# Expert biases of the slot tiles: from four bias products per tile to columns added by ScalarE's GELU in four parts

## The diff under test

Once per batch, four products with 15 columns each (one column per slot tile) give the biases of all tiles. They go to the last 60 columns of the first tile's PSUM bank, and one ScalarE copy scales them by 1/256 and puts them in SBUF, in room that the batch's byte masks no longer need. The bias products of every tile go. The GELU of 128x512 becomes four of 128x128, each with its own bias column. PE's first "up" of a batch waits for the copy of the biases.

```diff
+        _bias_room = m_key8[:].rearrange("p c k -> p (c k)")[:, 0:2 * CH * SLOT_TILES * 4].bitcast(F32)
+        tile_bias = [_bias_room[:, i * CH * SLOT_TILES:(i + 1) * CH * SLOT_TILES] for i in range(2)]
+        def tile_bias_bank(m):
+            return slot_bank(m, 0)[:, 512 - CH * SLOT_TILES:512]
...
+        slot_bias = sig("slot_biases_copied", 1)
...
 # ScalarE
+                        if k == 0:
+                            if m == 0:
+                                wait(act, masks, BATCH - 1, 2)
+                            nc.scalar.activation(tile_bias[m % 2], tile_bias_bank(m), ACT.Copy,
+                                                 scale=1.0 / W1_SCALE).then_inc(slot_bias.sem, 1)
                     elif kind == "up":
...
-                        nc.scalar.activation(slot_hidden[:, k % 2], slot_bank(m, k).rearrange("p (c k) -> p c k", c=CH),
-                                             ACT.Gelu, scale=1.0 / W1_SCALE).then_inc(slot_g.sem, 1)
+                        wait(act, slot_bias, m, 1)
+                        for c in range(CH):
+                            act_step = nc.scalar.activation(
+                                slot_hidden[:, k % 2, c], slot_bank(m, k)[:, c * P:(c + 1) * P], ACT.Gelu,
+                                bias=tile_bias[m % 2][:, c * SLOT_TILES + k:c * SLOT_TILES + k + 1],
+                                scale=1.0 / W1_SCALE)
+                        act_step.then_inc(slot_g.sem, 1)
...
 # TensorE, in the "in" step
+                        if k == 0:
+                            if m == 0:
+                                pe.wait_ge(s_eb1, 2)
+                            wait(pe, sort, m, SORT_STEPS)
+                            for c in range(CH):
+                                mm = nc.tensor.matmul(tile_bias_bank(m)[:, c * SLOT_TILES:(c + 1) * SLOT_TILES],
+                                                      eb1_rows[:, c], tile_hot[m % 2][:, 0:SLOT_TILES], start=True,
+                                                      stop=True)
                         mm.then_inc(slot_tr.sem, 1)
                     elif kind == "up":
...
-                            pe.wait_ge(s_eb1, 2)
+                        if k == 0:
+                            wait(pe, slot_bias, m, 1)
                         wait(pe, slot_in, m, k + 1)
...
-                        hot = tile_hot[m % 2][:, k:k + 1].broadcast_to([P, P])
                         for c in range(CH):
...
-                            nc.tensor.matmul(dst[:, cols], eb1_rows[:, c], hot, start=True, stop=False)
-                            nc.tensor.matmul(dst[:, cols], w_high, x_high, start=False, stop=False)
+                            nc.tensor.matmul(dst[:, cols], w_high, x_high, start=True, stop=False)
                             nc.tensor.matmul(dst[:, cols], w_high, x_low, start=False, stop=False)
                             mm = nc.tensor.matmul(dst[:, cols], w_low, x_high, start=False, stop=True)
```

## The program it belongs to

```python
h = jax.nn.gelu(jnp.einsum('bnd,edf->bnef', x, W1) + b1, approximate=False)   # b1: [8, 512]
y = jnp.einsum('bnef,efd->bned', h, W2) + b2
out = jnp.einsum('bne,bned->bnd', comb, y)
```

## Baseline

| | before |
|---|---|
| median of 3 runs | 513.39 us (512.42 to 514.13) |
| profiled execution | 510.84 us |
| its span | 509.1 us |
| mean granted TensorE clock | 0.976 |
| PE busy | 466.2 us (92%) |
| VectorE busy | 350.2 us (69%) |
| ScalarE busy | 284.7 us (56%) |
| GpSimd busy | 109.2 us (21%) |
| chain that ended last, by engine | PE 59%, DVE 24%, ACT 12% |

### Profiler output for the unedited kernel

The page is one execution under the profiler, slowest core; times in us unless marked ns, Lnnn a source line. Parts: engine busy times, 40 slices in busy tenths (PEclk is TensorE's granted clock), DMA queues, the critical chain, the costliest instruction groups (busy, mean ns, idle before and its releaser), DMA issues.

```text
span 509.1 us, 10566 instructions
## 1 busy us (share of the span) xinstructions
PE 466.2 (92%) x3770; PEld 262.9 (52%) x3770; DVE 350.2 (69%) x1117; ACT 284.7 (56%) x500; POOL 109.2 (21%) x147
## 2 busy tenths in 40 slices
PE   5999989999998999899999999999769889898995
PEld 2324433432445343254436884358748438795775
DVE  6989688699588889859786335176874226544786
ACT  2376437727825754753775456736344675448672
POOL 5710300040310030082002300360042240005210
PEclk9999999999999999999998998999869999899999
DMA  6693100000100000002000104010020410011000
GB/s 199 165 313 107 39 0 3 0 22 2 38 1 1 1 23 0 2 32 88 1 2 16 48 24 115 0 43 1 22 64 24 123 54 7 18 44 48 12 22 23
DMA packets 31978, 22.19 MB, mean 44 GB/s; under 512 B 5672, under 2 KB 28472, under 8 KB 31928
## 3 DMA queue, kind: packets, MB, share of 16 engines
q1 hardware_dynamic: 29528, 17.90, 12.1%
q0 software_dynamic: 1536, 3.15, 2.1%
q10 hardware_dynamic: 864, 0.47, 0.3%
HBM read 13.98 MB, written 7.54 MB: 42 GB/s over the span
## 4 chain that ended last, share of the span: by engine, by line
PE 59%; DVE 24%; ACT 12%; issue 3%; POOL 1%; DMA 1%; ACTq 0%; DVEq 0%; POOLq 0%
PE ps L1974 8%; DVE q_feat L1591 8%; PE ps L2035 5%; PE ps L2043 4%; ACT probs L956 4%; PE ps L2021 3%; PE ps L2018 3%; PE ps L1808 3%; PE ps L2074 2%; PE ps L1961 2%; PE ps L1962 2%; PE ps L2057 2%; PE ps L1964 2%; ACT L902 2%; PE ps L1963 2%
## 5 line engine op out<-in xcount | busy, mean ns | idle before, releaser
L1591 DVE TENSOR_REDUCE q_feat<-ps 128x6 f16<-128x924 f32 (+1 forms) x96 | 93.6, 1015 | 41.0 <-PE ps L2074 30.2
L956 ACT ACTIVATE probs<-ps 128x1024 f32<-128x1024 f32 x80 | 80.0, 1029 | 22.5 <-PE ps L2021 11.9
L1808 PE MATMUL ps<-ones,ident 128*128 128x512 f16 x171 | 48.7, 397 | 6.0 <-DVE minus_round L1187 4.7
L1974 PE MATMUL ps<-ew,hidden 128*128 x360 | 53.3, 296 | 0.0
L1974 PEld LDWEIGHTS ps<-ew,hidden 128*128 128x128 f32 x360 | 46.8, 204 | 1.9 <-issue 1.0
L1961 PE MATMUL ps<-tile_hot,eb_rows 128*128 128x128 f16 x180 | 40.8, 227 | 3.5 <-ACT slot_t L871 3.3
L871 ACT ACTIVATE slot_t<-ps 128x256 f16<-128x256 f16 x45 | 17.2, 383 | 43.1 <-PE ps L1948 43.1
L1962 PE MATMUL ps<-slot_t,ew_hi 128*128 128x128 f16 x180 | 41.0, 228 | 0.1
L722 POOL DMA_INDIRECT y_back<-slots_out,places x24 | 25.4, 1058 | 72.5 <-DMA slots_out<-hidden 66.0
L1964 PE MATMUL ps<-slot_t,ew_lo 128*128 128x128 f16 x180 | 40.8, 227 | 0.0
L1963 PE MATMUL ps<-slot_t,ew_hi 128*128 128x128 f16 x180 | 40.8, 227 | 0.0
(11 more groups left out here) (334 smaller groups left out, 1014.0 us busy)
## 6 DMA issues: line engine op xcount, KB each, us to landing
slot_rows<-slots_in SPq DMA_DIRECT2D x9, 256.0 KB, 3.4
slots_out<-hidden SPq DMA_DIRECT2D x9, 256.0 KB, 2.3
hidden<-moe_w_dram SPq DMA_DIRECT2D x1, 2048.0 KB, 10.5
slots_in<-slot_rows SPq DMA_DIRECT2D x2, 960.0 KB, 7.0
out_dram<-y_sum SPq DMA_DIRECT2D x4, 256.0 KB, 2.5
x_in<-x_dram SPq DMA_DIRECT2D x3, 256.0 KB, 2.9
slot_rows<-slots_in SPq DMA_DIRECT2D x3, 192.0 KB, 3.9
slots_out<-hidden SPq DMA_DIRECT2D x3, 192.0 KB, 2.1
```

Source lines behind the costliest of these rows:

```text
L956: nc.scalar.activation(probs[:, slot:slot + 2, :], bank(2 * (k % 2), 2).rearrange("p (c t) -> p c t", c=2), ACT.Exp).then_inc(exped[l].sem, 1)
L1591: nc.vector.tensor_reduce(shift[:, :, h0:h0 + n], scores.rearrange("p s (h k) -> p s h k", k=KEYS), AX_X, ALU.max, negate=True).then_inc(m ...
L1808: nc.tensor.matmul(bank(i), ident16[:], ones16[:].unsqueeze(1).broadcast_to([P, TILES, P]), start=True, stop=True)
L1974: mm = nc.tensor.matmul(slot_out_bank(m, k)[:, at:at + D], slot_hidden[:, k % 2, c], ew2_flat[:, c * D:][:, bass.ds(first_of[m, k], D)], s ...
```

## Expected

Slot stretches were taken as PE-bound, the dense last ones then limited by the loop through ACT. Savings of 0.9 + 3.0 + 1.4 us, less 1.2 set-up and 0.3 later ACT work, gave 3.8 us less: 509.6 us, range 506 to 515.

## On the chip

The edit hardly moved the run time (+0.41%).

The changed kernel takes 513.99 us (median of 20 runs, 512.33 to 515.77); the kernel before, measured beside it, 511.88 us (20 runs). The ratio is 1.0041, 95% interval 1.0027 to 1.0056: 2.1 us slower. Its profiled execution took 514.09 us, with a span of 512.4 us. The forecast was 3.8 us faster. Some executions of a kernel ran slower as a whole at a lower granted clock; ratios and intervals leave them out and medians do not, so a difference "by the ratio" can differ from that of the medians.

A forecast was written before the change was run, and what follows sets the result against it.

The forecast's parts named there:

- set-up: Ahead of each batch's first product: a small product, a copy and their round trip, 3 x 0.4 = 1.2 us more.
- The size of a GELU part: Slot tiles on ScalarE: a 128-column part takes 0.37 us, the next starts after 0.27; four take 1.18 us.
- the prediction's strongest way to a slower kernel: Slot tiles: a part holds ACT 0.32 us, 37 slots lose 0.13 us each, 519 us; slower by over 0.3%: 0.20.
- only 0.3 us of ScalarE's longer work would show elsewhere: Feed-forward: later ACT work there costs some 0.3 us.
- token scores between the slot tiles would hide the rest: Slots at 274 to 308 us: token scores between them hide ACT, 15 x 0.2 = 3.0 us less.
- The sum: Whole kernel: 0.9 + 3.0 + 1.4 - 1.2 - 0.3 = 3.8 us less.
- PE would save 0.22 us a tile: Slot tiles on PE: removing four bias products saves about 0.22 us each, 37 x 0.22 = 8.1 us at most.
- The prediction's 1.96 us for such a tile: Dense last slots: loop from transposes through the GELUs to PE, 0.65 + 1.18 + 0.13 us, keeping 0.06 us a slot.

## Looking back

### Why the prediction was wrong

The kernel became 2.1 us slower, not 3.8 us faster. **The main cause is the GELU in four parts: it costs 5 to 6 us, more than the removed bias products give back (3.8 us).** With the bias products left out and one wide GELU a tile the kernel took 508.89 us (ratio to before 0.9926); with the bias products left out and four GELUs, and no set-up, 513.86 us (1.0041). That is 5.0 us between the medians, 5.9 us by the ratios. These two run at nearly the same mean granted clock over their executions (0.971 and 0.972), so the step from one to the other is not one of the clock.

**The size of a GELU part was right.** The prediction priced the four parts by an estimate from a biased activation of 154 columns. Predicted were 1.18 us for the four; the trace shows 1.14. The page of the Trainium skill on "ScalarE: Activation LUTs", in "What ACT_TABLE_LOAD costs", puts an ACTIVATE with a bias pointer at about 280 ns and 0.833 ns an element, which for 128 columns makes an estimated 387 ns. The trace agrees: a part lasts 379 ns on the mean. From one start to the next it is (1.14 - 0.38) / 3 = 0.25 us. The 0.32 us that would have slowed every tile, the prediction's strongest way to a slower kernel, did not come about; the kernel became slower in another way.

**The step that failed first: that only 0.3 us of ScalarE's longer work would show elsewhere, and that token scores between the slot tiles would hide the rest.** The sum gave the 15 slot tiles of batch 0 (274 to 308 us) 3.0 us less, the last ones of batch 1 (377 to 399 us) 1.4 us less and the 15 of batch 2, which stand close together, 0.9 us less. Measured in the two profiles, tile 0 to 14 of batch 0 took 34.70 us instead of 34.02, tile 9 to 14 of batch 1 17.26 instead of 17.05, and in batch 2 tile 0 to 6 13.16 instead of 13.37, tile 7 to 14 14.51 instead of 14.49, with 1.16 us more in the expert projection between them, which the sum did not have at all. In the timelines ScalarE's pieces start one after the other in program order, and whatever lies behind the GELUs waits for them. In batch 0 that is the query copy (q_op) and, behind it, the copy of the next tile. The timeline of ScalarE in the kernel with bias products left out and the wide GELU:

```profile
287.16 0.60 ACT L890 ACTIVATE hidden<-ps 128x512 f32<-128x512 f32 x1
287.98 0.60 ACT L880 ACTIVATE hidden<-ps 128x512 f32<-128x512 f32 x1 [0.21 <-PE ps L1963]
288.47 0.59 ACT L946 ACTIVATE q_op<-ps 128x512 f16<-128x512 f16 x1
288.94 0.39 ACT L871 ACTIVATE slot_t<-ps 128x256 f16<-128x256 f16 x1
```

and in the changed kernel, with PE's wait for the tile's copy:

```profile
284.93 1.14 ACT L896 ACTIVATE hidden<-ps,m_key 128x128 f32<-128x128 f32 x4
285.93 0.62 ACT L909 ACTIVATE hidden<-ps 128x512 f32<-128x512 f32 x1
286.41 1.18 ACT L896 ACTIVATE hidden<-ps,m_key 128x128 f32<-128x128 f32 x4
287.43 0.65 ACT L965 ACTIVATE q_op<-ps 128x512 f16<-128x512 f16 x1
287.91 0.44 ACT L880 ACTIVATE slot_t<-ps 128x256 f16<-128x256 f16 x1
...
288.62 0.22 PE L1989 MATMUL ps<-slot_t,ew_hi 128*128 128x128 f16 x1 [0.44 <-ACT slot_t L880]
```

Two tiles' GELUs, the copy of the output rows and the query copy now stand without a gap, and that tile took 3.26 us where it had taken 2.72 us; 0.5 us, twice in this stretch. Against the kernel before, a tile of batch 1 beside the feed-forward's hidden copies (hq_t) rose from 2.36 to 2.88 us, one beside the copies of v_rest from 3.77 to 4.27. The same holds for the expert projection of the last sparse batch. The timeline of PE around its product, before:

```profile
436.70 1.60 PE L1833 MATMUL ps<-wp_c,xn_t 128*128 128x136 f32 x8 [2.30 <-ACT xn_t L829]
```

and in the changed kernel:

```profile
437.18 2.15 PE L1852 MATMUL ps<-wp_c,xn_t 128*128 128x136 f32 x8 [2.85 <-ACT xn_t L838]
```

PE, which had nothing else to do there, waited 2.85 us instead of 2.30 for the copy that stands behind the GELUs; the rest of that loss (2.15 us for a product that took 1.60) goes with the granted clock, 0.81 in this stretch against 0.85. With the bias products left out and the wide GELU the same product took 1.17 us after a wait of 2.30. At the end of the slot tiles the last output product waits for the last GELU openly, which it had not done before; in the changed kernel's timeline:

```profile
458.48 1.15 PE L2001 MATMUL ps<-ew,hidden 128*128 x8 [0.31 <-ACT hidden L896]
```

The first DVE work of the dense experts then comes 1.63 us later than before, where the last tile's copy was 1.06 us late: 0.6 us more.

**The second step that failed: that PE would save 0.22 us a tile.** The prediction took four products of 0.055 us, 0.22 us together, off each tile, 8.1 us at most over 37 tiles. Each chunk needs register instructions for the address of its expert's weights (one of them lasts 46 ns in the median, up to 92), and with three products a chunk the last chunks of a tile start 0.24 us apart, where four products had taken 0.22. In the last tiles of batch 2 this left 0.05 of the 0.22 us; with the bias products alone left out the kernel won 3.8 us in all. With the weights at fixed addresses the register instructions are gone and the chunks start 0.17 us apart; such a tile takes 1.73 us without the bias products against 1.95 with them, and the kernel 500.91 us against 507.18 (ratios to before 0.9770 and 0.9910, 7.2 us apart, with wide intervals). The prediction's 1.96 us for such a tile came out near the measured 2.01 (1.90 to 2.18) by luck: the period is 1.96 us also with the bias products left out and the wide GELU, where no long GELU stretches the loop, and before the change it was 2.01 too.

**The set-up (the small product, its copy and the waits for it), put at 1.2 us, cost nothing that can be measured**: with it alone added, the ratio is 0.9989 (0.9961 to 1.0017).

**The clock, which the sum left out, shifts the totals by as much as the parts are worth.** Four profiled kernels keep the bias products and four do not; in the stretch from 270 to 283 us the granted clock is 0.87 in each of the first four and 0.74 in each of the others. The rows of stretches, first of the kernel before, then of the changed one:

```profile
270.00:283.00 13.00, 11.74 (x117) 9.50 (x116) 8.56 (x22) 5.26 (x14) 6.13 (x6) 0.87 0.08 26
```

```profile
270.00:283.00 13.00, 11.36 (x100) 9.63 (x97) 8.56 (x22) 6.42 (x24) 6.18 (x6) 0.74 0.08 26
```

By these clocks the changed kernel spent an estimated 6.8 of the 13 us at 1.2 GHz and the kernel before 3.4, with 100 matmuls in the stretch against 117. An output product there took 2.02 us where it took 1.11 us before; the changed kernel first, then the kernel before:

```profile
276.87 2.02 PE L2001 MATMUL ps<-ew,hidden 128*128 x8
```

```profile
277.19 1.11 PE L1974 MATMUL ps<-ew,hidden 128*128 x8
```

The next tile's period was 2.91 us instead of 2.04. Elsewhere the clock fell the other way. The rows of stretches from tile 9 to tile 11 of batch 1, first of the kernel before, then with the bias products left out, then with four GELUs as well and no set-up:

```profile
378.29:385.56 7.27, 6.83 (x58) 5.71 (x58) 2.65 (x4) 1.71 (x4) 5.41 (x6) 0.70 0.15 47
```

```profile
377.08:382.55 5.47, 4.84 (x50) 3.83 (x50) 2.81 (x4) 1.71 (x4) 4.25 (x5) 0.99 0.16 55
```

```profile
379.25:386.10 6.85, 6.22 (x50) 5.15 (x50) 2.91 (x4) 2.23 (x7) 5.33 (x6) 0.68 0.17 57
```

So single stretches of two profiles must not be compared without their clocks: much of the 1.8 us won and of the 1.4 us lost again here goes with the clock.

Over the executions the mean clock is 0.974 before and 0.971 with the bias products left out; with four GELUs it is 0.983 with the bias products and 0.972 without. In the kernel before, executions at 0.969 to 0.970 took 512.98 us (median of 8) and those at 0.979 to 0.980 509.85 us (6), so 0.01 of mean clock goes with some 3 us. The parts run alone do not add up (-3.8 and +2.9 us against a measured +2.1), but at the same clock they do. At 0.969 to 0.970 it was 512.98 us before, 508.89 us with the bias products left out (3 executions), 518.67 us with four GELUs and all products (a single one) and 514.90 us with both changes and no set-up (5): 4.1 us won, 5.7 us lost, 514.6 us by their sum. The seven other executions with four GELUs and all products, at 0.983 to 0.986, took 514.79 us, 4.9 us more than before took at 0.979 to 0.980. So four GELUs cost 5 to 6 us with the bias products too, and the 2.9 us had a better clock in it. Why that kernel got the better clock stays open, and no run holds the clock fixed.

**What the pair of profiles overstates.** The spans differ by 3.3 us, the medians by 2.1. Of the 2.24 us more after the last tile some 0.6 us is the open GELU; the rest falls in the dense experts, whose code is the same, and goes with a granted clock of 0.97 instead of 1.00 from the last tile on. The rows of stretches at the end, of before (9.1 us) and of after (10.4 us):

```profile
500.00:509.10 9.10, 3.90 (x67) 3.58 (x64) 5.47 (x16) 0.77 (x2) 0.00 (x0) 0.99 0.10 30
```

```profile
502.00:512.40 10.40, 5.15 (x61) 4.83 (x58) 5.12 (x15) 0.40 (x1) 0.00 (x0) 0.83 0.09 26
```

Against it the stretch without slot work between batches 0 and 1 ran 0.97 us faster, at clock 1.00 instead of 0.95. The mean clocks are the same within 0.001 (20 executions of the changed kernel, 38 of the kernel before that were taken beside the other runs), so these dips bear on the profiles and not on the 2.1 us.

### What to carry to other kernels

An engine at 56% is not free: before moving work to it, list what stands behind the moved work in its queue, stage by stage, and price each of those as a delay of its consumer. A product removed from a chunk whose operands are addressed by registers saves its time only where the instruction stream is ahead; look at the spacing of the products that are left, and try fixed addresses to see the difference. Run the saving alone and the cost alone before judging the sum, and when they do not add up, compare executions at the same clock.

### What was not expected of the hardware

- Register instructions ahead of a chunk of matmuls spaced the chunks by 0.24 us when only three products of 0.055 us stood between them. Putting fixed addresses in place of the computed ones, with the bias products kept, made the kernel 4.6 us faster by itself (ratio 0.9910, 0.9866 to 0.9955).
- Less matmul work went with more time at half clock in one stretch: from 270 to 283 us the granted clock was 0.87 in all four kernels with bias products and 0.74 in all four without. In another, tile 9 to 11 of batch 1, it was 0.70 before and 0.99 with the bias products left out. The page of the Trainium skill on "TensorE: Matmul & The Clock Gate", in "What's actually happening", says that how many matmuls run slow varies from run to run with where the work falls against a free-running window. The executions here agree as far as that goes: the same kernel's mean clock moved between 0.970 and 0.980 in 20 executions of the changed kernel.
- Four activations of 128 columns with a bias column took 1.14 us from the start of the first to the end of the last, one of 512 columns without bias 0.59 us.
